# Expert layers of a two-block transformer: inverted routing lists, gathered inputs, and outputs added by the scatter to residual rows in DRAM

**Profiler page.** The page is one execution under the profiler, slowest core; times in us unless marked ns, Lnnn a source line. Parts: engine busy times, 40 slices in busy tenths (PEclk is TensorE's granted clock), DMA queues, the critical chain, the costliest instruction groups (busy, mean ns, idle before and its releaser), DMA issues. The chain is left out here.

```text
span 2013.2 us, 38936 instructions
## 1 busy us (share of the span) xinstructions
PE 1625.7 (81%) x13584; PEld 1380.7 (69%) x13584; DVE 1230.4 (61%) x3226; ACT 928.6 (46%) x2237; POOL 514.7 (26%) x766
## 2 busy tenths in 40 slices
PE   4999958998629999917999999858885269999970
PEld 4888735664529999916777777646654169999970
DVE  3666646775338888834555555446664158888852
ACT  1222123555227777714455554525553046666640
POOL 1222232220030000035556566422110410000015
PEclk8999967999759999959999999968997579999995
DMA  4000026541256666720000000055532435655623
GB/s 130 1 0 0 1 57 140 125 114 31 81 183 220 217 210 209 249 58 1 1 1 2 1 1 1 2 118 139 124 83 120 150 127 175 210 191 183 214 76 119
DMA packets 119771, 204.50 MB, mean 102 GB/s; under 512 B 14728, under 2 KB 89160, under 8 KB 115528
## 3 DMA queue, kind: packets, MB, share of 16 engines
q1 hardware_dynamic: 112000, 180.33, 29.7%
q0 software_dynamic: 7648, 22.55, 3.1%
HBM read 157.04 MB, written 45.61 MB: 101 GB/s over the span
## 5 line engine op out<-in xcount | busy, mean ns | idle before, releaser
L2866 ACT ACTIVATE a_PR<-a_S,a_negmax 128x128 f32<-128x128 f32 (+1 forms) x256 | 105.8, 425 | 138.2 <-DVE a_negmax L2798 131.9
L2300 ACT ACTIVATE x_PT<-x_T 128x1024 f32<-128x1024 f32 x128 | 130.8, 1022 | 75.6 <-PE x_T L2429 49.1
L1468 PE MATMUL e1m_U<-e1m_XT_lo,e1m_WU_hi 128*128 128x256 f32 (+1 forms) x552 | 162.9, 295 | 1.4 <-DVE e1m_XT_lo L1559 1.4
L1469 PE MATMUL e1m_U<-e1m_XT_hi,e1m_WU_hi 128*128 128x256 f32 (+1 forms) x552 | 156.7, 284 | 0.0
L1470 PE MATMUL e1m_U<-e1m_XT_hi,e1m_WU_lo 128*128 128x256 f32 (+1 forms) x552 | 156.5, 284 | 0.0
L1468 PE MATMUL e0m_U<-e0m_XT_lo,e0m_WU_hi 128*128 128x256 f32 x480 | 137.6, 287 | 1.4 <-DVE e0m_XT_lo L1559 1.4
L2714 POOL TENSOR_TENSOR a_PR<-a_PR,a_rinv 128x128 f32<-128x128 f32 (+1 forms) x256 | 122.8, 506 | 61.9 <-DVE a_rinv L2802 61.9
L1469 PE MATMUL e0m_U<-e0m_XT_hi,e0m_WU_hi 128*128 128x256 f32 x480 | 135.9, 283 | 0.0
L1470 PE MATMUL e0m_U<-e0m_XT_hi,e0m_WU_lo 128*128 128x256 f32 x480 | 135.9, 283 | 0.0
L1551 DVE TENSOR_TENSOR e1m_WU_lo<-e_WU,e1m_WU_hi 128x512 fp32r<-128x512 f32 x138 | 89.2, 647 | 54.0 <-ACT e1m_WU_hi L1516 46.7
L2189 DVE CUSTOM_DVE_ANT_0 x_summed<-x_S,x_maskneg 128x256 f32<-128x256 f32 x256 | 93.2, 420 | 38.4 <-PE x_S L2445 37.8
(11 more groups left out here) (390 smaller groups left out, 5620.5 us busy)
## 6 DMA issues: line engine op xcount, KB each, us to landing
e_WU<-in_L_ffn_w SPq DMA_DIRECT2D x30, 1024.0 KB, 7.8
e_WU<-in_L_ffn_up_proj SPq DMA_DIRECT2D x23, 704.0 KB, 4.3
e_WU<-in_L_ffn_gate_proj SPq DMA_DIRECT2D x23, 704.0 KB, 6.0
e_WD<-in_L_ffn_w SPq DMA_DIRECT2D x15, 1024.0 KB, 10.5
e_WD<-in_L_ffn_down_proj SPq DMA_DIRECT2D x23, 640.0 KB, 7.6
x_k_rows<-x_K SPq DMA_DIRECT2D x16, 512.0 KB, 2.9
x_Ks<-x_k_rows SPq DMA_DIRECT2D x32, 256.0 KB, 4.5
x_q_rows<-x_Q SPq DMA_DIRECT2D x16, 512.0 KB, 2.9
```

What stands on the lines that cost most here:

```text
L1468: pe.matmul(out, hi, XT_lo[n][:, kk, :], start=(kk == 0), stop=False)
L1469: pe.matmul(out, hi, XT_hi[n][:, kk, :], start=False, stop=False)
L2300: act.activation(PT[n % RING][:, :, :, :].rearrange("p k t s -> p (k t s)"), T2[:, :], ACT.Exp, scale=SC)\
L2866: act.activation(PR[n % RP][:, c], S[n % 4][:, t * SEQ:t * SEQ + P * (t + 1)], ACT.Exp, bias=negmax[:, n % RS, t:t + 1], scale=1.0, accum_ ...
```

**Old kernel.**

| quantity | value |
|---|---|
| time, median of 3 runs | 2019.51 us (2018.84 to 2031.92) |
| the profiled execution's own time | 2015.07 us |
| its span | 2013.2 us |
| busy: PE, DVE, ACT, POOL | 1625.7, 1230.4, 928.6, 514.7 us |
| first layer: GpSimd's first instruction | at 524.18 us |
| first layer: store of a group and of the next | at 797.89 and 815.35 us |
| second layer: first LayerNorm statistics | at 1543.88 us |
| second layer: store of a group and of the next | at 1931.90 and 1945.38 us |

**Reference program.**

```python
def _L0_ffn_ref(x, router_w, router_b, w1, b1, w2, b2):
    logits = jnp.einsum('bsd,de->bse', x, router_w) + router_b
    top1 = jnp.argmax(jax.nn.softmax(logits, axis=-1), axis=-1)
    out = jnp.zeros_like(x)
    for i in range(E):
        h = jnp.einsum('bsd,df->bsf', x, w1[i]) + b1[i]
        a, g = jnp.split(h, 2, axis=-1)
        y = jnp.einsum('bsh,hd->bsd', a * jax.nn.sigmoid(g), w2[i]) + b2[i]
        out = out + jnp.where((top1 == i)[..., None], y, 0.0)
    return out

def _L1_ffn_ref(x, router_w, gate_proj, up_proj, down_proj):
    probs = jax.nn.softmax(jnp.einsum('btd,de->bte', x, router_w), axis=-1)
    w, idx = jax.lax.top_k(probs, 2)
    w = w / jnp.sum(w, axis=-1, keepdims=True)
    # each token: the sum over its two experts of  w * down(silu(gate(x)) * up(x))

x = x + _L0_attn_ref(_layernorm(x), ...)
x = x + _L0_xattn_ref(_layernorm(x), ...)
x = x + _L0_ffn_ref(_layernorm(x), ...)      # first expert layer ("e0")
x = x + _L1_attn_ref(_layernorm(x), ...)
x = x + _L1_xattn_ref(_layernorm(x), ...)
x = x + _L1_ffn_ref(_layernorm(x), ...)      # second expert layer ("e1")
```

**Modification.** Each expert layer becomes one block. The rank of each token is turned round into a list by slot: for each of the top x 16 token tiles VectorE makes a one-hot of the row within the group, and TensorE multiplies it by the tile's number, the position and (second layer) the weight in three bf16 parts, so that each slot finds its token and its weight. Normalised rows are stored in token order to DRAM while LayerNorm runs tile by tile; each group's 256 rows are gathered by two indirect DMAs. The first eight groups have the experts 0 to 7, known ahead of routing; the rest are taken from the list. x is stored to rows in DRAM; each group's output (times its weight, in the second layer) is added to these rows by two indirect DMAs with an add, one group after another; empty slots go to spare rows. The first layer reads x back, the second copies the rows to the output in DRAM. The loops over groups are unrolled. The semaphores are cleared ahead of each expert layer (before: once, behind the first). A function that nothing calls is deleted.

```diff
-def expert_layer(nc, name, x, consts, w, top, hidden, next_loads):
+def expert_layer(nc, name, x, consts, w, top, hidden, next_loads, out=None):
...
-        route_rows(nc, name, x, consts, w, top, E, GR, GROUPS, MOST, xs_rows, slot_u, expert_i, weight, first_weights)
...
+    h_rows = nc.dram_tensor(f"{name}_h", (ROWS, DM), F32).ap()
+    y_rows = nc.dram_tensor(f"{name}_y", (ROWS + SLOTS, DM), F32).ap()
...
+        @block.sync
+            load(0)
+            for u in range(BATCH):
+                sp.wait_ge(s_h, 2 * u + 2)
+                sp.dma_start(h_rows[u * SEQ:(u + 1) * SEQ, :].rearrange("(t p) n -> p t n", p=P), HR[u % 4][:, :, :])\
+                  .then_inc(s_hs[u % 4], 16)
+            load(1)
+            sp.dma_start(y_rows[0:ROWS, :].rearrange("(t p) n -> p t n", p=P), x[:, :, :]).then_inc(s_acc, 16)
+            for g in range(2, GROUPS):
+                if g == E:
+                    sp.wait_ge(s_expert, 1)
+                load(g)
+            load_ahead(sp, next_loads, s_ahead)
+            sp.wait_ge(s_ys[0], stored(GROUPS - 1))
+            sp.wait_ge(s_ys[1], stored(GROUPS - 2))
+            if out is None:
+                for q in range(4):
+                    sp.dma_start(x[:, q * 4:(q + 1) * 4, :],
+                                 y_rows[q * 4 * P:(q + 1) * 4 * P, :].rearrange("(t p) n -> p t n", p=P))\
+                      .then_inc(s_got[q], 16)
...
+            else:
+                flat = out.rearrange("b s n -> (b s) n")
+                for q in range(2):
+                    sp.dma_start(flat[q * ROWS // 2:(q + 1) * ROWS // 2, :], y_rows[q * ROWS // 2:(q + 1) * ROWS // 2, :])\
+                      .then_inc(s_out, 16)
...
+        @block.gpsimd
+            def gather(g):
+                n = g % 2
+                if g >= 2:
+                    pool.wait_ge(s_xt, g - 1)
+                for t in range(TT):
+                    pool.indirect_dma_start(out=XR[n][:, t, :], out_offset=None, in_=h_rows,
+                                            in_offset=bass.IndirectOffsetOnAxis(ap=from_u[:, t, g:g + 1], axis=0))\
+                        .then_inc(s_xr[n], 16)
+
+            def scatter(g):
+                n = g % 2
+                pool.wait_ge(s_ye, g + 1)
+                for t in range(TT):
+                    where = bass.IndirectOffsetOnAxis(ap=to_u[:, t, g:g + 1], axis=0)
+                    if t == 0 and g > 0:
+                        pool.wait_ge(s_ys[1 - n], stored(g - 1))
+                    pool.indirect_dma_start(out=y_rows, out_offset=where, in_=YS[n][:, t, :], in_offset=None,
+                                            compute_op=ALU.add).then_inc(s_ys[n], 16)
...
+            gather(0)
+            gather(1)
+            pool.wait_ge(s_acc, 16)
+            for g in range(GROUPS):
+                if g > 0:
+                    if g + 1 < GROUPS:
+                        gather(g + 1)
+                    scatter(g - 1)
+            scatter(GROUPS - 1)
...
+        @block.tensor
+            for i in range(KT):
+                pe.wait_ge(s_oh, i + 1)
+                for t in range(TT):
+                    last = pe.matmul(IDX[:, t * CG:(t + 1) * CG], row_hot[i % OHR][:, t * P:(t + 1) * P], rhs[:, :, i, :],
+                                     start=(i == 0 and t == 0), stop=(i == KT - 1), skip_group_check=True)
+                last.then_inc(s_ohf, 1)
...
+        @block.vector
+            for i in range(KT):
+                if i >= OHR:
+                    dve.wait_ge(s_ohf, i - OHR + 1)
+                dve.tensor_scalar(row_hot[i % OHR][:, :], rows256[:, :], row_f[:, i:i + 1], None, ALU.is_equal)\
+                   .then_inc(s_oh, 1)
...
+            def y_copy(g):
+                n = g % 2
+                dve.wait_ge(s_dn, g * NM + NM)
+                if g >= 2:
+                    dve.wait_ge(s_ys[n], stored(g - 2))
...
-        combine_rows(nc, name, x, top, ys_rows, slot_u, weight)
```

More of the change, by code:

```diff
@@ L1278, in expert_layer @@
     GROUPS = (top * ROWS - E) // GR + E
+    MORE = GROUPS - E
     SLOTS = GROUPS * GR
     MOST = ROWS // GR
+    KT = top * TILES
+    COLS = 2 if top == 1 else 5
+    OHR = 4
     glu_bias = "b1" in w
@@ L1625, in route_rows @@
         iota = sb("iota", [P, 32])
+        rows256 = sb("rows256", [P, SEQ], BF16)
+        iota_gr = sb("iota_gr", [P, 32])
+        after = sb("after", [P, 1])
+        after1 = sb("after1", [P, 1])
+        at = sb("at", [P, 1])
+        trash = sb("trash", [P, TT, GROUPS])
+        tile_no = sb("tile_no", [P, top, TILES], BF16)
         stats = sb("stats", [P, TILES, 6])
@@ L1662, in route_rows @@
         s_h = sem("h")
+        s_hs = [sem(f"h_stored{n}") for n in range(4)]
         s_tr = sem("transposed")
@@ L1666, in route_rows @@
         s_ch = sem("chosen")
+        s_cn = sem("counts")
         s_rk = sem("ranks")
-        s_cn = sem("counts")
         s_mg = sem("margin")
         s_wt = sem("weights")
-        s_slot = sem("slots")
         s_expert = sem("experts")
-        s_first = sem("first_weights")
-        s_sc = sem("scattered")
+        s_ing = sem("in_group")
+        s_c0 = sem("rhs_position")
+        s_c1 = sem("rhs_tile")
+        s_cw = sem("rhs_weights")
+        s_oh = sem("row_hot")
+        s_ohf = sem("row_hot_free")
+        s_idx = sem("indices")
+        s_go = sem("gather_lists")
+        s_acc = sem("residual_stored")
+        s_w = [sem(f"weights{n}") for n in range(2)]
+        s_b = [sem(f"biases{n}") for n in range(2)]
+        s_xr = [sem(f"rows{n}") for n in range(2)]
+        s_wuh = sem("up_weights_hi")
+        s_wul = sem("up_weights_lo")
+        s_wdh = sem("down_weights_hi")
+        s_wdl = sem("down_weights_lo")
+        s_xt = sem("x_transposed")
+        s_xh = sem("xT_hi")
+        s_xl = sem("xT_lo")
+        s_up = sem("up")
+        s_sg = sem("sigmoid")
+        s_hd = sem("hidden")
+        s_hh = sem("hidden_hi")
+        s_hl = sem("hidden_lo")
+        s_dn = sem("down")
+        s_ye = sem("y_out")
+        s_ys = [sem(f"y_stored{n}") for n in range(2)]
+        s_ahead = sem("ahead")
+        s_got = [sem(f"got{n}") for n in range(4)]
+        s_out = sem("out")
         loads = [(router[:, :, :], w["router"].rearrange("(k p) e -> p k e", p=P)), (prefix_f[:, :], w["prefix"]),
@@ L1679, in route_rows, with weights_in, stored, ahead @@
         LOADED = 16 * len(loads)
+        W_DMAS = 3 + (1 if REST else 0)
+        CG = COLS * GROUPS
+        def weights_in(g):
+            return 16 * W_DMAS * (g // 2 + 1)
+        def stored(g):
+            return 32 * (g // 2 + 1)
+        def ahead(f):
+            return (f, f // NM % 2, f % NM) if f < GROUPS * NM else None
         block = ctx.enter_context(nc.Block())
@@ L1684, in _ @@
             for dst, src in loads:
                 sp.dma_start(dst, src).then_inc(s_load, 16)
-            sp.wait_ge(s_zset, 1)
-            for z in range(ZDMAS):
-                rows = min(ZROWS, SLOTS - z * ZROWS)
-                zv = xs_rows[z * ZROWS:z * ZROWS + rows, :].rearrange("(p r) n -> p (r n)", p=P)
-                sp.dma_start(zv, zeros[:, 0:rows * DM // P]).then_inc(s_zero, 16)
-            sp.wait_ge(s_expert, 1)
-            first_weights(sp, s_first)
+            load(0)
@@ new lines, in _ @@
+            load_ahead(sp, next_loads, s_ahead)
[6 more added lines that the diff above has]
+                      .then_inc(s_got[q], 16)
+                for q in range(4):
+                    sp.wait_ge(s_got[q], 16)
+            else:
+                flat = out.rearrange("b s n -> (b s) n")
+                for q in range(2):
+                    sp.dma_start(flat[q * ROWS // 2:(q + 1) * ROWS // 2, :], y_rows[q * ROWS // 2:(q + 1) * ROWS // 2, :])\
+                      .then_inc(s_out, 16)
+                sp.wait_ge(s_out, 32)
@@ new lines, in _ @@
+            for u in range(BATCH):
+                a, b = 2 * u, 2 * u + 2
+                pool.wait_ge(s_mom, 2 * u + 2)
+                pool.tensor_tensor(vareps[:, a:b], mv[:, a:b, 1], consts["ln_eps"][:, a:b], ALU.add).then_inc(s_veps, 1)
+                pool.wait_ge(s_veps, u + 1)
+                pool.tensor_tensor(rstd[:, a:b], vareps[:, a:b], consts["mhalf"][:, a:b], ALU.pow).then_inc(s_rstd, 1)
+            pool.wait_ge(s_ing, 1)
+            pool.tensor_tensor(rhs[:, 1, :, :], in_group[:, :, :],
+                               tile_no[:, :, :].rearrange("p k t -> p (k t)").unsqueeze(2).broadcast_to([P, KT, GROUPS]),
+                               ALU.mult).then_inc(s_c1, 1)
@@ new lines, in _, with route_logits, x_transposes, up @@
+            for n in range(4):
+                pool.wait_ge(s_hs[n], 32)
+            pool.wait_ge(s_go, 1)
+            gather(0)
[8 more added lines that the diff above has]
+        @block.tensor
+        def _(pe):
+            def route_logits(u):
+                pe.wait_ge(s_tc, u + 1)
+                for t in range(TT):
+                    T = 2 * u + t
```

(247 more changed lines are left out.)

1088 lines of the change are left out of this document (110 added, 978 removed), and 5 rows, old and new, of the table USES.

**Effect.** The edit saved 5.7% of the run time.

With the change the kernel takes 1907.74 us (median of 4 runs, 1906.19 to 1909.98) against 2021.96 us for the kernel before, run beside it: a ratio of 0.9428, 95% interval 0.9392 to 0.9464. The medians differ by 114.2 us. The two profiled executions have spans of 2013.2 and 1906.2 us, a difference of 107.0 us: the profiled execution of the kernel before took 2015.07 us, 6.9 us less than its median. What its longer runs spend the difference on, no profile shows.

The account below looks back on a forecast made before the run. TensorE was taken to bound both group loops, unchanged, and to wait ahead of and behind them; 30 + 43 + 24 + 10 = 107 us, less about 7, gives 100 us saved: 1920 us, range 1885 to 1960.

Parts of the forecast that it names:

- four stages: Ahead of and behind the group loops of both expert layers: 30 + 43 + 24 + 10 = 107 us less.
- Second layer behind the loop: After the last output copy, 61 us: one accumulating scatter (about 7) and a 2 MB copy (about 10) remain, 43 us less.
- ahead of it: Second layer before its loop: list inversion and two gathers replace 32 scatters, landing and reload; with tile-by-tile LayerNorm, 30 us less.
- list inversion: Second layer, ahead of the loop: about 15 us, with 32 one-hot rows at 0.3 us and some wide VectorE steps.
- LayerNorm tile by tile: Second layer, ahead of the loop: doing LayerNorm by tiles gives about 5 us of the 30 us expected there.
- First layer ahead of the loop: Before the first expert layer's loop, where 16 scatters held GpSimd from 562.9 to 583.1 us: 24 us less.
- First layer behind the loop: After the last store at 861.7, where gathers ran to 887.7 us: 10 us less, since x must be read back whole.
- The 7 us taken off for clearing semaphores and unrolled loops: Whole kernel: one more clearing of semaphores and the unrolled loops cost about 7 us, taking 107 us down to 100 us.
- The way to the other side: Group loops: ordered accumulating scatter pairs take 20 us, not 13.5, adding 187 us, ending about 2107; slower by over 1%: 0.07.

**Why the time came out in the range, and which terms were off.**

**Main cause.** The kernel before moved rows by indirect DMAs on GpSimd, one after another at about 1.27 us each, ahead of the loops and behind them, while TensorE stood still: it was busy for 0.00 us from 1580 to 1625 us and from 1958 to 1999 us. The change leaves on the path two gathers ahead of a loop and one group's two scatters behind it; the rest runs inside the loops, where TensorE is busy throughout. That the moves set these stretches is shown by the kernel before with 16 of 32 moves left out each way in the second layer: it took 1978.32 us instead of 2019.69 us, with 21.5 us less between the slot list and the first rows and 20.7 us less behind the loop. And with the back part alone put back as before, the changed kernel took 1971.49 us instead of 1907.74 us, so the back part carries 63.8 us of the gain.

**The sum.** For the four stages 107 us were forecast and 107.9 us measured. This close a match is luck: one stage came 7.2 us short and another 7.3 us over.

**Second layer behind the loop (43 us forecast, 45.8 measured) and ahead of it (30 forecast, 28.0 measured).** Both terms held, the second by two errors that cancel. From the slot list to the first group's rows the time fell by 28.0 us, from 51.1 to 23.1, where about 24 were forecast, because the old stretch had been read only up to the first split of weights, as 46 us. Inside it the list inversion was put at about 15 us and took 15.2: its 32 one-hot rows took 6.39 us, 0.20 each instead of 0.3, and the other steps more. The term that was too large is LayerNorm tile by tile, put at about 5 us: the time from the first statistics to the logits fell only from 25.1 to 23.7 us. Not VectorE but TensorE's transposes and logits set the pace of the new order, 2.45 us for each pair of row tiles, at a granted clock of 0.51 (1515.7 to 1539.4 us). The old time depends on the clock as well: the same code took 28.1 us in the first layer, and 28.1 us in the second in the run that left out half the moves. There the 96 matmuls kept TensorE busy for 17.4 us at a granted clock of 0.59, and for 14.43 us at 0.73 in the stretch of 25.1 us. Against 28.1 us the new order gains 4.4.

**First layer ahead of the loop (24 us forecast, 16.8 measured).** The moves did their part: from the slot list to the first rows the time fell from 32.1 to 14.2 us, 17.9 us less. What did not come is the gain of LayerNorm tile by tile: the logits came 27.5 us after the first statistics instead of 28.1. VectorE stood still for 6.4 us ahead of the fifth pair of row tiles, because the stores that free the row buffers were queued behind 3 MB of weights; with these stores queued first the logits came after 23.7 us and the front was 3.8 us shorter, though the median stayed at 1907.73 us. Another 1.6 us went to the clearing of semaphores. The 16 scatters were also not alone in holding the loop up before. When the first weights were again asked for only after routing, with the new gathers kept, 11.3 us of this layer's gain went. In the kernel before, the second group's last weights were asked for at 570.7 us and landed within 15.8 us, the last scatter was issued at 582.1 us and landed within 7.6 us: with fewer moves alone the weights would have been the next wait.

**First layer behind the loop (10 us forecast, 17.3 measured).** Ten us off a stretch read as 26 us left about 16 us for the new part, and 15.1 us were measured: that side was sized well. The old part was read too short: from the last store to the end of the last gather's instruction are 26.0 us, but from the last output copy to the next layer's first statistics, with landing, adds and the ends of blocks, are 32.5 us.

**The 7 us taken off for clearing semaphores and unrolled loops.** This term did not come. From the last write of x to the first statistics the clearing costs 1.6 us more in the first layer (2.13 us instead of 0.54) and 1.9 us more in the second (2.39 instead of 0.53), both already inside the stages above. The unrolled loops were not longer: 267.2 against 267.3 us, and 318.3 against 321.5 us. Outside the four stages, 6.1 us were lost ahead of the first expert layer, in code that the change does not touch, and 5.2 us gained in the loops and between the layers. Without the 7 us the forecast would have been about 1913 us, nearer to the measured 1907.74.

**The way to the other side.** Slower by ordered, accumulating scatters that take 20 us for each group: this did not come. In the second layer's loop a scatter with the add lands 3.7 to 8.5 us after its issue (median 7.1) and holds GpSimd for 1.6 us; the two scatters of a group start 1.9 us apart, so a pair lands within a group's 13.7 us, and GpSimd has 7.3 us of them to spare. With plain stores instead of the adds the second layer's loop took 318.8 us against 318.3 us.

The Trainium skill ("DMA: Bandwidth & Descriptors", section "Issuing engine by pattern") sends indirect transfers to GpSimd. The traces agree: every gather and scatter here stands on that engine, 1.25 to 1.9 us apart, and in the kernel before it is this row of instructions that sets the second layer's front and back.

**What to carry to other kernels.**

Indirect DMAs that stand alone on the path cost their number times the spacing on GpSimd (here 16 fewer gave 21.5 and 20.7 us, 1.3 us for each): look for stretches in which one engine issues and TensorE is at zero, and move these transfers into a loop that another engine bounds. When a wait is taken away, ask what ended next to it: here the first weights, which had to be loaded ahead of routing for the gain in the first layer to show. Measure a stretch from the last row of useful work to the next one, not from the first to the last instruction of the engine that is to be relieved.

**What the runs showed beside that.**

- Accumulating scatters into DRAM did not slow the loops: TensorE is busy for 180.00 of the 180 us from 1700 to 1880 us in both kernels, at a granted clock of 1.00, although GpSimd's busy time there rose from 9.29 to 69.54 us.
- While the second layer routes, TensorE runs at the lower of its two levels (1.2 GHz): the granted clock is 0.52 from 1515 to 1540 us in the changed kernel. Ahead of it TensorE was busy for 7.72 of the 15 us from 1500 to 1515 us (granted clock 0.89), and for 7.51 of the 10 us before that (1.00).
- In the first layer of all, before any changed code runs, the time from GpSimd's first LayerNorm root to its third is 49.5 us before and 54.6 us after; the kernel before with half the moves has 49.4, and the three other experiments on the changed kernel 53.1 to 54.8. Of the 5.1 us, 3.7 lie in 36 equal matmuls of 128 x 256 for keys, values and gate, which stand 0.12 us apart before and 0.21 us apart in the changed kernel, as in these rows of TensorE, before and after:

```profile
25.87 0.28 PE L81 MATMUL ret_FB<-ret_hT_hi,ret_wk_lo 128*128 128x256 f32 x1
25.99 0.28 PE L82 MATMUL ret_FB<-ret_hT_hi,ret_wk_hi 128*128 128x256 f32 x1
...
26.42 0.41 PE L81 MATMUL ret_FB<-ret_hT_hi,ret_wk_lo 128*128 128x256 f32 x1
26.63 0.41 PE L82 MATMUL ret_FB<-ret_hT_hi,ret_wk_hi 128*128 128x256 f32 x1
```

The granted clock reads 1.00 in both from 15 to 30 us. Why TensorE is slower there in the changed kernel and in the three kernels made from it stays open.
